# First attention: rows of maxima through the spare bank, and last blocks that end without a transfer

## The chip, the cores and the metric

The kernel runs on the eight cores of one Trainium2 chip. Each core takes one image of the batch, with a program of its own and no traffic between them. The metric is the time on the device of the slowest core, in microseconds (us). On each core five engines run their own instruction streams and meet at semaphores: TensorE (PE in the profile, its weight loads PEld), VectorE (DVE), ScalarE (ACT), GpSimd (POOL) and SyncE (SP). Matmuls write to PSUM, which has eight banks of 128x512 fp32.

## The reference

Four layers on x of shape (8, 64, 64, 64), 4096 pixels an image. The layers with attention are 0, 1 and 3, here called the first, second and third; layer 2 is two binary convolutions between the second and the third.

```python
# layer 0
xq = fq_act(x, s_in)                       # clip(round(x/s)) * s
q, k, v = conv1x1(xq, wq, bq), conv1x1(xq, wk, bk), conv1x1(xq, wv, bv)    # 32 channels each
z = softmax(q^T k, over k) v
z = fq_act(z, s_in)
x = fq_act(xq + conv1x1(z, wp, bp), s_out)
# layer 1
similarity = exp(-(|q|^2 + |k|^2 - 2 q k) / (2 sigma^2));  x = x + softmax(similarity) v
# layer 3
scores = f^T g;  beta = softmax(scores, over the first index);  x = gamma * h beta + x
```

Layers 0 and 3 need the maximum of every row of scores before the exponential.

## The kernel before

Each attention works on 4 blocks of 1024 queries (BLOCKS) by 32 chunks of 128 keys (CHUNKS): a step is one chunk of one block, and the program is laid out in slots, one step a slot, from a table of start slots. In a slot of the first attention TensorE makes two matmuls of scores (line 1054, into banks 0 to 2 in turn), ScalarE takes two exponentials (line 892) into one of six buffers of probs, and TensorE weighs the chunk of two slots before (line 1083, values by probs, into ps_o). Each engine walks the slots in order, so that what stands ahead of an instruction on its engine holds it up.

The softmax also needs the sum of probs over all chunks. This adding is dealt out by chunk: TENSOR_CHUNKS go to TensorE as four more matmuls with ones; VECTOR_CHUNKS are added by VectorE into sum_v (line 1514); QUEUE_CHUNKS are added by transfers that GpSimd issues with an adding write into sum_v (lines 711, 713), in up to two chains, each transfer waiting for the one before; all others, POOL_CHUNKS, are added by GpSimd into sum_p (line 693). At the end of a block TensorE adds up the partial sums (line 1083 in the first attention, 1120 in the third). A buffer of probs comes free when it is weighed and added; the exponential of a chunk waits for the buffer of six chunks before.

The shift by the maximum is folded into the scores. Per query the maxima come from matmuls (line 1196) into a ring of three banks (3 and the two of ps_m), each read by a VectorE reduction (line 1265). While block j runs, the 64 maxima of block j+1 are made, and the first of block j+2 follow from three slots before the end of block j. When block j+1's are complete, VectorE and GpSimd find the greatest (own_parts), and in the slot in which chunk 30 is scored TensorE turns them into rows (eight matmuls, line 963) in the two banks of ps_m; in the next slot, ahead of the exponentials of chunk 31, ScalarE copies these rows to q (line 877). The scores of the next block wait for this copy (rows_taken).

ps_d is the spare bank (SPARE). During blocks 1 to 3 of the first attention it carries the end of the first layer and the start of the second for the block before: wp (out of z, line 1022), qk (line 926), v (line 955), rows (line 963). GpSimd does the quantising for it: z (lines 638, 640 and 627 to 631 on 128x256, once for each block) and the end (five operations on 128x512, lines 627 to 631), between its sums.

In the last block of the third attention denominators() collects the sums as soon as chunk 31's exponentials are there; the kernel ends soon after.

Of the kernel before, what the change touches and what calls it, by code (L numbers as in the profile page):

```python
# [29 lines left out]
ACT = mybir.ActivationFunctionType  # L30
# [44 lines left out]
def chunks_where(taken):  # L75
    return [c for c in range(CHUNKS) if taken(c)]


TENSOR_CHUNKS = {0: [[10, 20, 30, 31]] + [[4, 10, 12, 20, 29, 30, 31]] * (BLOCKS - 2) + [[5, 30, 31]],
                 1: [chunks_where(lambda c: c >= 10 and c % 3 == 2 or c >= CHUNKS - 2)]  # L80
                 + [chunks_where(lambda c: c >= 10 and c % 3 == 1 or c >= CHUNKS - 2)] * (BLOCKS - 1),
                 3: [[16, 29, 30, 31]] * (BLOCKS - 1) + [[29, 30, 31]]}

VECTOR_CHUNKS = {0: [[]] * (BLOCKS - 1) + [chunks_where(lambda c: c % 2 == 0 and c < CHUNKS - 2)],
                 1: [[0, 2, 3, 5, 6, 7, 8, 15, 16]] + [[]] * (BLOCKS - 1),
# [5 lines left out]

def chained(L, j, chain):

    if L == 1 or j == BLOCKS - 1 and chain:
        return []
    first = QUEUE_START[L] if j < BLOCKS - 1 else 7
    return chunks_where(lambda c: first <= c < CHUNKS - 4 and c % (2 * CHAINS) == (3, 1)[chain])


QUEUE_CHUNKS = {L: [[chained(L, j, chain) for chain in range(CHAINS)] for j in range(BLOCKS)] for L in LAYERS}  # L100
# [234 lines left out]
def program(nc, a_x, a_wall, a_fq, a_conv, a_convn, a_vec, a_cst, out):  # L335
    ctx = ExitStack()
    with ctx:
# [414 lines left out]
        def _(act):  # L752
# [120 lines left out]
            for slot in range(SLOTS):  # L873
                if slot in SHIFT and SHIFT[slot][0] == 0:
                    L, j = SHIFT[slot]
                    act.wait_ge(rows_ready[L], j + 1)
                    act.activation(q[L][PARTS:P, j * BLOCK:(j + 1) * BLOCK],  # L877
                                   ps_m[PARTS:P, :, :].rearrange("p a b -> p (a b)"), ACT.Copy).then_inc(rows_taken[L], 1)
                now = attention_step(slot)
                if now:  # L880
                    L, g = now
                    if L == 1:
                        if g >= 4:

                            act.wait_ge(probs_ready[1], (g - 4) // 2 + 1)
                        act.wait_ge(scores_ready[1], g + 1)
                        act.activation(sim[:, g % 4, :], s_tile(g), ACT.Exp).then_inc(sim_ready, 1)  # L887
                    else:
                        free_probs(L, g)
                        for t in range(2):  # L890
                            act.wait_ge(scores_ready[L], 2 * g + t + 1)
                            act.activation(probs_of(L, g)[:, bank(t)], landing(score_bank(L, g, t)), ACT.Exp)\  # L892
                                .then_inc(probs_ready[L], 1)
                before = attention_step(slot, 2)
                if before and before[0] == 1 and before[1] % 2 == 0:
                    second_exp(before[1])
                for L in (0, 3):
                    take_weighted(act, act_copy, slot, L)
                if slot:
                    for t in TASKS[slot - 1]:  # L900
                        task(*t)
                for L, j, i in MAXIMA[slot]:
                    if j == 0:
                        find_excess(L, i)

        @block.tensor
        def _(pe):
# [119 lines left out]
            def score(L, g):  # L1027
# [2 lines left out]
                    into(2 * (g % 2), 2 * (g % 2) + 1)  # L1030
                if c == 0:

                    pe.wait_ge(rows_taken[L], (4 if L == 1 else 1) * (j + 1))
                if g == 0 and L != 1:

                    pe.wait_ge(pool_ready, KEYS_STEP)
# [176 lines left out]
            for slot in range(SLOTS):  # L1213
                now = attention_step(slot)
                if now:
                    score(*now)
                if slot in ROWS_OF_MAXIMA:
                    L, j = ROWS_OF_MAXIMA[slot]
                    into(MAX_BANK, MAX_BANK + 1)
                    pe.wait_ge(own_ready[L], j + 1)  # L1220
                    for h in range(2):

                        if L == 3:
                            mm = as_rows(own_parts[3], ps_m[D * h:D * (h + 1), 0, :], h)
                            reader[MAX_BANK] = (rows_taken[3], j + 1)
                        else:
                            mm = as_rows(own_parts[0], ps_m[PARTS:P, h, :], h)
                            reader[MAX_BANK + h] = (rows_taken[0], j + 1)
                    mm.then_inc(rows_ready[L], 1)
                for of in MAXIMA[slot][:1]:  # L1230
                    maximum(*of)
                for L in LAYERS:
                    before = attention_step(slot, WEIGH_LAG[L])
                    if before and before[0] == L:
                        weigh(*before)
                    for after, what in ((0, denominators), (SPREAD_LAG, spread_inverses)) if L else ():
                        done = slot - START[L] - DEN_LAG[L] - after
                        if done % CHUNKS == 0 and 0 < done // CHUNKS <= BLOCKS:
                            if what is spread_inverses or done // CHUNKS < BLOCKS:
                                what(L, done // CHUNKS - 1)  # L1240
                for of in MAXIMA[slot][1:]:
                    maximum(*of)
                for t in TASKS[slot]:
                    task(*t)
# [411 lines left out]
```

## Time and profile before

| | |
|---|---|
| median of 3 runs | 855.18 us (853.91 to 856.22) |
| the profiled execution | 855.46 us, span 853.7 us on core 1 |
| spans of the cores | 845.9 to 853.7 us |
| first attention, blocks 0 to 3 (core 1) | about 64 to 300 us |
| second attention | about 300 to 547 us |
| third attention | about 604 to 853.7 us |
| busy | PE 91%, ACT 71%, POOL 71%, DVE 59% |

The busy shares are means over stages with different limits, and a busy PE is not one at its peak. A row of the timeline gives the start, the duration, the engine, the line and the tiles; the bracket behind it gives the idle time just before and what ended it.

### The profile page before, as it was taken

What the parts mean: (1) busy time and instruction counts of PE and PEld (TensorE: products, weight loads), DVE (VectorE), ACT (ScalarE), POOL (GpSimd) and SP (SyncE); (2) the same over time, 40 slices, a digit from 0 to 9 for tenths busy, and PEclk for the clock granted to TensorE, in tenths of its full rate; (3) what the DMA queues carried; (4) which work ended last, traced back from release to release, by engine and by line L of the source; (5) the groups of instructions that cost most, each with busy time, mean ns of one, the idle gap of its engine ahead of it and who ended that gap; (6) DMA issues with size and microseconds to landing.
All of it is one profiled execution on the core that took longest, in us unless ns stands there. A gap on an engine that the chain in (4) does not pass through costs nothing.

```text
span 853.7 us, 12983 instructions; the slowest of 8 cores (845.9 to 853.7 us)
## 1 busy us (share of the span) xinstructions
PE 776.4 (91%) x4832; PEld 224.1 (26%) x4832; DVE 500.9 (59%) x735; ACT 603.1 (71%) x853; POOL 609.4 (71%) x420
## 2 busy tenths in 40 slices
PE   4879999999998989999999999767989999989997
PEld 1233333333332322221122221332222222222221
DVE  6768858758725446049330030255678979888363
ACT  2556656666686689999999999365646756667673
POOL 8606869759769557869889799470028978799595
PEclk9788999999999799999999999996559999999999
DMA  4103834925822400000000000000003918548243
GB/s 134 44 13 91 158 74 107 181 54 121 171 51 70 98 1 20 0 1 1 1 1 0 1 1 1 1 1 1 0 1 99 173 50 174 111 110 169 51 87 66
DMA packets 18639, 53.12 MB, mean 62 GB/s; under 512 B 3216, under 2 KB 5904, under 8 KB 18576
## 3 DMA queue, kind: packets, MB, share of 16 engines
q0 software_dynamic: 12528, 45.62, 25.9%
q1 hardware_dynamic: 6048, 6.67, 2.8%
q8 instruction: 38, 0.62, 0.3%
q14 instruction: 25, 0.20, 0.1%
HBM read 2.86 MB, written 1.05 MB: 5 GB/s over the span
## 4 chain that ended last, share of the span: by engine, by line
PE 64%; issue 10%; ACT 10%; DVE 7%; POOL 7%; DMA 2%; ACTq 0%; SPq 0%; DVEq 0%; POOLq 0%
PE ps_o L1107 20%; PE ps_s L1054 11%; PE ps_o L1083 8%; PE ps_m L1196 6%; POOL sum_p L693 4%; PE ps_s L1196 4%; ACT probs L867 3%; PE ps_d L1120 3%; ACT sim L887 2%; PE ps_d L955 1%; DMA sum_v<-probs 1%; ACT probs L892 1%; PE ps_s L1172 1%; PE ps_d L1149 1%; PE ps_s L1173 1%
## 5 line engine op out<-in xcount | busy, mean ns | idle before, releaser
L693 POOL TENSOR_TENSOR sum_p<-sum_p,probs 128x1024 f32<-128x1024 f32 x169 | 421.3, 2493 | 39.9 <-ACT probs L892 20.9
L892 ACT ACTIVATE probs<-ps_s 128x512 f32<-128x512 f32 x512 | 276.9, 596 | 147.9 <-PE ps_s L1054 137.1
L1107 PE MATMUL ps_o<-probs,values 128*64 128x512 f32 x1024 | 278.5, 623 | 13.2 <-ACT probs L867 9.0
L1265 DVE TENSOR_REDUCE maxes<-ps_m 128x1 f32<-128x512 f32 x252 | 167.9, 686 | 36.1 <-PE ps_m L1196 32.8
L1054 PE MATMUL ps_s<-q,k 128*128 128x512 f16 x512 | 160.0, 394 | 5.2 <-ACT probs L892 4.5
L887 ACT ACTIVATE sim<-ps_s 128x1024 f32<-128x1024 f32 x128 | 130.1, 1092 | 6.8 <-PE ps_s L1054 6.6
L867 ACT ACTIVATE probs<-sim 128x2048 f32<-128x2048 f32 x64 | 126.8, 1981 | 1.6 <-PE ps_o L1107 1.5
L1265 DVE TENSOR_REDUCE maxes<-ps_s 128x1 f32<-128x512 f32 x132 | 90.7, 687 | 26.2 <-PE ps_s L1196 18.9
L1196 PE MATMUL ps_m<-k,q 96*128 96x512 f16 (+1 forms) x252 | 88.5, 398 | 6.0 <-ACT q L877 2.8
L713 POOL DMA_DIRECT2D sum_v<-probs x73 | 71.7, 989 | 23.4 <-ACT probs L892 17.1
L1083 PE MATMUL ps_o<-probs,values 128*32 128x256 f32 x1024 | 85.1, 404 | 0.3 <-ACT unnorm L754 0.3
L1107 PEld LDWEIGHTS ps_o<-probs,values 128*64 128x64 f32 x1024 | 51.4, 135 | 100.3 <-issue 56.4
L602 DVE COPY unnorm<-ps_o 128x512 f32<-128x512 f32 x4 | 2.8, 692 | 127.5 <-PE ps_d L1120 83.5
L693 POOL TENSOR_TENSOR sum_p<-probs 128x1024 f32<-128x1024 f32 x12 | 29.3, 2444 | 58.2 <-ACT probs L892 42.3
L1054 PEld LDWEIGHTS ps_s<-q,k 128*128 128x128 f16 x512 | 37.6, 99 | 122.8 <-issue 47.3
L670 POOL TENSOR_SCALAR own<-own 128x8 f32<-128x8 f32 x8 | 3.9, 483 | 84.4 <-DVE own L1379 84.4
L1514 DVE TENSOR_TENSOR sum_v<-sum_v,probs 128x1024 f32<-128x1024 f32 x26 | 50.3, 1934 | 22.7 <-ACT probs L892 14.3
L1196 PE MATMUL ps_s<-k,q 96*128 96x512 f16 (+1 forms) x132 | 52.9, 400 | 0.6 <-DVE maxes L1265 0.4
L1054 PE MATMUL ps_s<-k,q 32*128 32x512 f16 x256 | 51.9, 392 | 1.3 <-ACT probs L892 1.3
L1196 PEld LDWEIGHTS ps_m<-k,q 96*128 96x128 f16 (+1 forms) x252 | 21.2, 95 | 79.2 <-DVE maxes L1265 63.9
L1260 DVE CUSTOM_DVE_ANT_0 sim<-ps_s,sim 128x512 f32<-128x512 f32 x44 | 30.1, 692 | 13.4 <-ACT sim L843 11.1
L843 ACT ACTIVATE sim<-ps_s 128x512 f32<-128x512 f32 x44 | 26.2, 597 | 13.9 <-PE ps_s L1178 7.1
(212 smaller groups left out, 740.2 us busy)
## 6 DMA issues: line engine op xcount, KB each, us to landing
sum_v<-probs POOLq DMA_DIRECT2D x87, 512.0 KB, 4.7
xin<-in_x SPq DMA_DIRECT2D x4, 256.0 KB, 8.0
out<-x SPq DMA_DIRECT2D x4, 256.0 KB, 3.5
q<-high SPq DMA_DIRECT2D x28, 32.0 KB, 2.0
k<-high SPq DMA_DIRECT2D x28, 32.0 KB, 1.9
x<-in_convn SPq DMA_DIRECT2D x1, 576.0 KB, 9.0
q<-low SPq DMA_DIRECT2D x14, 32.0 KB, 1.9
k<-low SPq DMA_DIRECT2D x14, 32.0 KB, 1.9
```

Source lines behind the costliest of these rows:

```text
L693: tt(total[:, :], other, probs_of(L, g), ALU.add).then_inc(pool_sum[L], 1)
L713: pool.dma_start(total, probs_of(L, g), accum_op=ALU.add).then_inc(queue_sum[L][chain], 16)
L867: act.activation(probs[:, to:to + 2, :], sim[:, at:at + 2, :], ACT.Exp).then_inc(probs_ready[1], 1)
L887: act.activation(sim[:, g % 4, :], s_tile(g), ACT.Exp).then_inc(sim_ready, 1)
L892: act.activation(probs_of(L, g)[:, bank(t)], landing(score_bank(L, g, t)), ACT.Exp)\
L1054: mm = pe.matmul(ps_s[:, at, :], keys, queries, start=True, stop=True)
L1083: mm = pe.matmul(ps_o[D * a:D * (a + 1), col:col + width], left, right[:, a * width:(a + 1) * width], start=(c == 0 and n == 0), stop=(las ...
L1107: mm = pe.matmul(ps_o[half(t), :], values[L][:, c, :], probs_of(L, g)[:, bank(t)], start=(c == 0), stop=(c == CHUNKS - 1))
L1196: pe.matmul(landing(at), left, right, start=True, stop=True).then_inc(max_ready[L], 1)
L1260: dve.tensor_tensor_reduce(excess(i), landing(pair_banks(i)[0]), excess(i), 1.0, LEAST, ALU.add, ALU.max, maxes[:, at:at + 1]).then_inc(ma ...
L1265: dve.tensor_reduce(maxes[:, at:at + 1], landing(max_bank(L, i)), AX.X, ALU.max).then_inc(max_taken[L], 1)
L1514: tt(total, other, probs_of(L, g), ALU.add).then_inc(vector_sum[L], 1)
```

## The change

```diff
-TENSOR_CHUNKS = {0: [[10, 20, 30, 31]] + [[4, 10, 12, 20, 29, 30, 31]] * (BLOCKS - 2) + [[5, 30, 31]],
+TENSOR_CHUNKS = {0: [[10, 20, 30, 31]] + [[4, 10, 12, 20, 29, 30, 31]] * (BLOCKS - 2) + [[5, 7, 11, 13, 27, 30, 31]],
...
-                 3: [[16, 29, 30, 31]] * (BLOCKS - 1) + [[29, 30, 31]]}
+                 3: [[16, 29, 30, 31]] * (BLOCKS - 1) + [[27, 29, 30, 31]]}
...
-    if L == 1 or j == BLOCKS - 1 and chain:
+    last_block = j == BLOCKS - 1
+    if L == 1 or last_block and (L == 0 or chain):
         return []
-    first = QUEUE_START[L] if j < BLOCKS - 1 else 7
-    return chunks_where(lambda c: first <= c < CHUNKS - 4 and c % (2 * CHAINS) == (3, 1)[chain])
+    first, end = (7, CHUNKS - 8) if last_block else (QUEUE_START[L], CHUNKS - 4)
+    return chunks_where(lambda c: first <= c < end and c % (2 * CHAINS) == (3, 1)[chain])
...
-                    act.activation(q[L][PARTS:P, j * BLOCK:(j + 1) * BLOCK],
-                                   ps_m[PARTS:P, :, :].rearrange("p a b -> p (a b)"), ACT.Copy).then_inc(rows_taken[L], 1)
+                    for t in range(2):
+                        act_copy(q[0][PARTS:P, pixels(j, t)], ps_d[D * t:D * (t + 1), :]).then_inc(rows_taken[0], 1)
...
-                    pe.wait_ge(rows_taken[L], (4 if L == 1 else 1) * (j + 1))
+                    pe.wait_ge(rows_taken[L], {0: 2, 1: 4, 3: 1}[L] * (j + 1))
...
-                    into(MAX_BANK, MAX_BANK + 1)
+                    into(*(SPARE,) if L == 0 else (MAX_BANK, MAX_BANK + 1))
...
-                            mm = as_rows(own_parts[0], ps_m[PARTS:P, h, :], h)
-                            reader[MAX_BANK + h] = (rows_taken[0], j + 1)
+                            mm = as_rows(own_parts[0], ps_d[D * h:D * (h + 1), :], h)
+                            reader[SPARE] = (rows_taken[0], 2 * (j + 1))
```

Three things. In the first attention the rows of maxima are written to the spare bank, one half below the other, and ScalarE copies them out in two copies of 32x512 in place of one of 32x1024. In its last block there is no transfer: of the chunks 7, 11, 15, 19, 23 and 27 that were added by transfers, 7, 11 and 27 go to TensorE, which also takes 13 from GpSimd, and 15, 19 and 23 go to GpSimd; TensorE no longer adds up a sum of transfers at the block's end. In the last block of the third attention chunk 27 goes from the transfers to TensorE, so that the last transfer is that of chunk 23.

TensorE at the end of block 0 of the first attention, with the semaphores waited for: the scores of chunk 30, the rows of maxima (own_parts), maxima (k,q) and the weighing of a chunk. Before:

```order
L1054 MATMUL ps_s<-q,k 128x512 [waits probs_ready_0] x2
L963 MATMUL ps_m<-ident,own_parts 32x128 [waits own_ready_0,max_taken_0]
L963 MATMUL ps_m<-ident,own_parts 32x128 x7
L1196 MATMUL ps_m<-k,q 128x512 [waits rows_taken_0]
L1083 MATMUL ps_o<-probs,values 32x256 [waits probs_ready_0]
L1083 MATMUL ps_o<-probs,values 32x256 x3
L1196 MATMUL ps_s<-k,q 128x512 [waits max_taken_0]
L1196 MATMUL ps_m<-k,q 128x512 [waits rows_taken_0]
```

And in the changed kernel:

```order
L1055 MATMUL ps_s<-q,k 128x512 [waits probs_ready_0] x2
L964 MATMUL ps_d<-ident,own_parts 32x128 [waits own_ready_0,rows_taken_0]
L964 MATMUL ps_d<-ident,own_parts 32x128 x7
L1197 MATMUL ps_m<-k,q 128x512 [waits max_taken_0]
L1084 MATMUL ps_o<-probs,values 32x256 [waits probs_ready_0]
L1084 MATMUL ps_o<-probs,values 32x256 x3
L1197 MATMUL ps_s<-k,q 128x512 [waits max_taken_0]
L1197 MATMUL ps_m<-k,q 128x512 [waits max_taken_0]
```

The order is the same; the rows no longer wait for the readings of maxima (max_taken), and the maxima behind them no longer for the copy of the rows (rows_taken).

GpSimd in the last block of the first attention, from the last operation of z on: sums (sum_p), transfers (DMA), and the quantising of the end (t and x). Before:

```order
L631 TENSOR_TENSOR z<-z,t 128x256 [waits pool_step]
L711 DMA sum_v<-probs 128x1024 [waits probs_ready_0,pv_done_0]
L693 TENSOR_TENSOR sum_p<-sum_p,probs 128x1024 [waits probs_ready_0,pool_sum_0]
L713 DMA sum_v<-probs 128x1024 [waits probs_ready_0,queue_sum_0_0]
L627 TENSOR_SCALAR t<-x,vec 128x512 [waits end_ready]
...
L631 TENSOR_TENSOR x<-x,t 128x512 [waits pool_step]
L693 TENSOR_TENSOR sum_p<-sum_p,probs 128x1024 [waits probs_ready_0,pool_sum_0]
L713 DMA sum_v<-probs 128x1024 [waits probs_ready_0,queue_sum_0_0]
L693 TENSOR_TENSOR sum_p<-sum_p,probs 128x1024 [waits probs_ready_0,pool_sum_0]
```

And in the changed kernel:

```order
L632 TENSOR_TENSOR z<-z,t 128x256 [waits pool_step]
L694 TENSOR_TENSOR sum_p<-sum_p,probs 128x1024 [waits probs_ready_0,pool_sum_0]
L628 TENSOR_SCALAR t<-x,vec 128x512 [waits end_ready]
...
L632 TENSOR_TENSOR x<-x,t 128x512 [waits pool_step]
L694 TENSOR_TENSOR sum_p<-sum_p,probs 128x1024 [waits probs_ready_0,pool_sum_0] x7
```

Ahead of the quantising two transfers are gone; behind it stand seven sums in a row (chunks 15, 17, 19, 21, 23, 25 and 29), where five sums (13, 17, 21, 25, 29) and four transfers took turns.

## Rows read from the trace of the kernel before

**Rows 1.** Cores: span and mean granted TensorE clock of each.

```profile
core 1: 853.7 us, clock 0.938
...
core 4: 847.1 us, clock 0.950
```

**Rows 2.** Timeline, core 1, ends of blocks 0 and 1 of the first attention.

```profile
114.40 0.61 PE L963 MATMUL ps_m<-ident,own_parts 128*32 128x128 f16 x8 [0.40 <-DVE maxes L1265]
...
115.04 1.02 ACT L877 ACTIVATE q<-ps_m 32x1024 f16<-32x1024 f32 x1
...
116.11 0.39 PE L1196 MATMUL ps_m<-k,q 96*128 96x512 f16 x1 [1.11 <-ACT q L877]
...
118.54 1.09 ACT L892 ACTIVATE probs<-ps_s 128x512 f32<-128x512 f32 x2 [2.48 <-PE ps_s L1054]
...
176.48 1.02 ACT L877 ACTIVATE q<-ps_m 32x1024 f16<-32x1024 f32 x1
```

**Rows 3.** Timeline, core 1, a copy of 32x512 by ScalarE.

```profile
249.41 0.59 ACT L754 ACTIVATE q<-ps_d 32x512 f16<-32x512 f32 x1
```

**Rows 4.** Timeline, core 4, the copies of the rows.

```profile
115.36 1.02 ACT L877 ACTIVATE q<-ps_m 32x1024 f16<-32x1024 f32 x1
...
175.22 1.02 ACT L877 ACTIVATE q<-ps_m 32x1024 f16<-32x1024 f32 x1
```

**Rows 5.** Timeline, core 1, last block of the first attention.

```profile
259.32 1.10 PE L1022 MATMUL ps_d<-z,wall 128*128 128x256 f32 x4 [1.10 <-POOL z L631]
...
261.86 7.72 ACT L892 ACTIVATE probs<-ps_s 128x512 f32<-128x512 f32 x14
...
263.04 0.98 POOL L627 TENSOR_SCALAR t<-x,vec 128x512 f32<-128x512 f32 x1
...
270.73 3.32 POOL L693 TENSOR_TENSOR sum_p<-sum_p,probs 128x1024 f32<-128x1024 f32 x1
...
274.13 2.06 ACT L892 ACTIVATE probs<-ps_s 128x512 f32<-128x512 f32 x4 [4.54 <-POOL sum_p L693]
...
278.72 2.06 ACT L892 ACTIVATE probs<-ps_s 128x512 f32<-128x512 f32 x4 [1.96 <-DMA sum_v<-probs]
...
285.63 1.08 ACT L892 ACTIVATE probs<-ps_s 128x512 f32<-128x512 f32 x2 [0.61 <-PE ps_s L1054]
...
287.61 1.09 ACT L892 ACTIVATE probs<-ps_s 128x512 f32<-128x512 f32 x2 [0.89 <-PE ps_s L1054]
...
288.40 1.16 PE L955 MATMUL ps_d<-wall,x 64*128 64x128 f32 x8
...
293.49 3.16 ACT L892 ACTIVATE probs<-ps_s 128x512 f32<-128x512 f32 x6
```

**Rows 6.** Windows, core 1: us, busy (x instructions) by engine, PEclk, DMA share, GB/s.

```profile
117.10:120.50 3.40, 3.40 (x14) 0.80 (x14) 2.12 (x4) 1.09 (x2) 2.47 (x2) 0.50 0.25 48
...
274.10:287.80 13.70, 12.57 (x59) 3.63 (x59) 3.44 (x4) 7.33 (x15) 7.27 (x5) 0.50 0.61 124
...
601.80:642.80 41.00, 37.49 (x105) 10.05 (x104) 27.24 (x70) 22.09 (x39) 5.77 (x6) 0.50 0.00 1
```

**Rows 7.** Timeline, core 1, third attention's last block: sums of GpSimd and VectorE.

```profile
799.23 2.36 POOL L693 TENSOR_TENSOR sum_p<-probs 128x1024 f32<-128x1024 f32 x1 [5.59 <-ACT probs L892]
...
804.82 1.23 DVE L1514 TENSOR_TENSOR sum_v<-probs 128x1024 f32<-128x1024 f32 x1 [13.35 <-PE ps_d L1120]
...
822.79 5.95 POOL L693 TENSOR_TENSOR sum_p<-sum_p,probs 128x1024 f32<-128x1024 f32 x2
```

**Rows 8.** Timeline, core 1, the end of the kernel.

```profile
840.89 0.86 POOL L713 DMA_DIRECT2D sum_v<-probs  x1
...
843.64 0.61 PE L1120 MATMUL ps_d<-sum_v,ones 128*32 128x256 f32 x8
...
845.51 0.64 PE L1120 MATMUL ps_d<-sum_v,ones 128*32 128x256 f32 x8 [1.25 <-DMA sum_v<-probs]
...
845.96 0.61 PE L1120 MATMUL ps_d<-sum_p,ones 128*32 128x256 f32 x8
```

More of the change, by code:

```diff
@@ L875, in _ @@
                     L, j = SHIFT[slot]
-                    act.wait_ge(rows_ready[L], j + 1)
-                    act.activation(q[L][PARTS:P, j * BLOCK:(j + 1) * BLOCK],
-                                   ps_m[PARTS:P, :, :].rearrange("p a b -> p (a b)"), ACT.Copy).then_inc(rows_taken[L], 1)
+                    act.wait_ge(rows_ready[0], j + 1)
+                    for t in range(2):
+                        act_copy(q[0][PARTS:P, pixels(j, t)], ps_d[D * t:D * (t + 1), :]).then_inc(rows_taken[0], 1)
                 now = attention_step(slot)
```

## The prediction

> **What bounds the kernel now.** I read the cores first, then the windows by stage, then the timeline of the places where the change acts, and for each wait there who ended it. The cores differ: core 1 sets the time with the lowest mean clock, core 4 is 6.6 us shorter [rows 1]. So what a stage costs has to be read with the clock that it was granted.
>
> The first attention runs 32 chunks per block in step: TensorE makes scores, ScalarE takes exponentials, TensorE weighs. Undisturbed, seven chunks pass ScalarE in 7.72 us, 1.10 a chunk [rows 5]. The change touches three places that depart from this pace.
>
> Place one, the ends of blocks 0 and 1. TensorE turns the maxima into rows. That waits 0.40 us for a VectorE reading of the same banks, ScalarE then copies the rows out in 1.02 us, and TensorE's next maximum waits 1.11 us for this copy, because it wants one of the two banks. The exponentials of chunk 31 follow after 2.48 us of idle ScalarE. Block 1 ends in the same way at 176.48 [rows 2]. All engines that matter stand in this wait.
>
> Place two, the last block of the first attention. GpSimd has its quantising (five operations, 263.04 to 270.7) before the sum of chunk 13. This sum takes 3.32 us, and the exponential of chunk 19, which wants that buffer, waits 4.54 us. Two chunks later the same happens with a transfer: 1.96 us [rows 5]. And TensorE's clock is at half from 274.1 to 287.8 [rows 6], where a chunk takes 1.98 us (285.63 to 287.61) instead of 1.10 [rows 5]. The block's exponentials end at 293.49 + 3.16 = 296.65.
>
> Place three, the end of the kernel: four matmuls wait 1.25 us for the transfer of chunk 27, which GpSimd issues at 840.89, after its sums of the chunks before [rows 8].
>
> **The change part by part.** *Rows through the spare bank.* At the ends of blocks 0 and 1 the 0.40 and the 1.11 us go: 1.51 us of TensorE each. The upper bound is ScalarE's: two copies of 32x512 take 2 x 0.59 = 1.18 us (the nearest row is one from the same bank, [rows 3]), so 0.16 more than now; chunk 31 could start at 115.04 + 1.18 = 116.22 instead of 118.54, 2.3 us sooner. Between the two stands TensorE's own work; I take 1.8, nearer to TensorE's own idle time, for it must issue the same three maxima and one weighing first. At block 2 the maxima are over before the rows, nothing waits, and the copies cost 0.16 us; at the first block the scores wait for the copies anyway. Together I put these two at nothing (bounds -0.3 and +0.3). The spare bank is next asked for by the rows of the second attention one slot later, behind a score, maxima and a weighing, so that the copies are over; if they are not, it costs at most their 1.18 us.
>
> The clock comes with it. On core 1 the copies at the ends of blocks 0 and 1 are 176.48 - 115.04 = 61.44 us apart, on core 4 175.22 - 115.36 = 59.86 us [rows 2, 4]. Right behind the wait core 1 is at half clock, at 0.50 from 117.1 to 120.5 [rows 6]; core 4, with the same wait, has the higher mean clock [rows 1]. A fall thus costs 1.6 us, there is one behind each of the two waits, and I count half of it back: 0.8 each (bounds 0 and 1.6). Sum of this part: 2 x 1.8 + 2 x 0.8 = 5.2 us.
>
> *Last block without transfers.* Six transfers go from GpSimd's queue (chunks 7, 11, 15, 19, 23, 27). TensorE takes 7, 11, 13 and 27, GpSimd 15, 19 and 23 and gives 13 away: nine sums instead of seven. Each chunk on TensorE is four matmuls, 0.45 us (845.51 to 845.96, [rows 8]); that of chunk 7 lies in the 1.10 us for which TensorE waits for z [rows 5], those of 11 and 13 ahead of a wait for GpSimd, that of 27 is paid for by the chain that need not be added at the end. I cost them at nothing; without cover they are 1.3 us.
>
> What does the block run into instead? GpSimd adds chunk 9 at once after z, from about 259.1 (TensorE's wait for z ends at 259.32, [rows 5]), so it ends at 261.5; its quantising takes 7.7 us as now and ends at 269.2, 1.5 us sooner. Chunk 19 waits for nothing then. But six sums stand in a row (15 to 25), and exponential 31 needs the last. A sum takes GpSimd 2.36 us alone, VectorE 1.23 us alone, and in the third attention, where both add, two of GpSimd's and one of VectorE's take 5.95 us together, which is 2 x 2.36 + 1.23 [rows 7]: they take turns. In the new block there is one of VectorE's to each of GpSimd's, 3.6 us for two chunks. So chunk 25 is added at 269.2 + 6 x 2.36 + 5 x 1.23 = 289.5, and the exponentials end 1.1 later at 290.6: **6.0 us** sooner.
>
> The other bound is the clock. TensorE would idle much in this regime, and I expect a stretch at half clock again. At full pace the block would end at 271.6 (chunk 19 done) + 12 x 1.10 + 2 x 1.1 for the values (the row at 288.40, [rows 5]) = 287.0; each us at half clock costs 1 - 1.10/1.98 = 0.44 us, so 13.7 us of it cost 6.1 and the end is 293.1: 3.6 us sooner. I take 4.5, between the two.
>
> *Chunk 27 of the third attention on TensorE.* The additions at 843.64 are followed by those that wait for the transfer at 845.51, 1.87 us later instead of 0.45, so 1.42 us are lost now [rows 8]. The transfer before this one (chunk 23) is long there, and GpSimd's last sum starts earlier, with no issue before it. Four matmuls (0.45) come in at chunk 27, which TensorE pays in full, as it runs there without a gap. 1.42 - 0.45 = 1.0 us, bounds 0.8 (the next wait is for GpSimd's sum) and 1.4 (the four lie in a wait).
>
> **Sum.** 5.2 + 4.5 + 1.0 = 10.7 us. The profiled execution took 855.46 us (span 853.7), so 844.8; the median of the runs is 0.3 lower, so **844.5 us**.
>
> The Trainium skill, "SBUF — State Buffer", section "SBUF: two separate sides", says that VectorE and GpSimd share one pair of ports as an exclusive lock, which a VectorE operation with two SBUF inputs also needs against a GpSimd operation that reads SBUF. This speaks against the change, as it moves adding from transfers, which need no such turn, to GpSimd. The trace agrees (5.95 us for what takes 2.36, 2.36 and 1.23 alone). By the rule the last block gives what the sum has; without it the block would give the figure of the first rival.
>
> **Rivals.** *A, nobody takes turns and the clock stays.* The block then ends at 287.0, 9.6 us sooner; the boundaries give 2 x (2.3 + 1.6) = 7.8, the tail 1.0: 18.4 us, 837 us. Against it: the 5.95 us [rows 7].
>
> *B, the clock takes it back.* Everything moves as written, but TensorE, waiting for GpSimd at every second chunk, stays at half clock for some 20 us of the last block (cost 9 us, end at 296, gain 0.6), and the falls behind the boundaries stay: 2 x 1.5 + 0.6 + 1.0 = 4.6 us, 851 us. For it: the present block fell to half after its wait, and the stage at 601.8 stayed there for 41 us [rows 6].
>
> *C, absorbed.* The boundaries gain nothing lasting, because VectorE's readings of the maxima catch up with the same delay, and the last block is held by GpSimd: within 2.6 us of now.
>
> *D, slower.* The place is the last block of the first attention. If the clock falls at the wait for z (258.6) already and stays at half as long as the 41 us of [rows 6], the cost is 41 x 0.44 = 18.0 us on the end at 287.0, so 305.0, 8.4 us later than now; less 5.2 and 1.0 that is 2.2 to 3 us slower, some 858 us. It decides from a stretch of 36 us on. Against it: now the clock outlives the same wait for z and only falls behind the longer wait at 274.1.
>
> **How the numbers follow.** Forecast (841 to 848) 0.50; A (835 to 841) 0.14; B (848 to 852.6) 0.22; C 0.10; D 0.04. The range that leaves out no more than 2 in 10 is 838 to 850.5: all of the forecast, two thirds of A, and three quarters of B. Faster by over 0.3% (2.6 us), which is about what a measurement of this kernel can tell from no change, is forecast, A and B: 0.86. Within it 0.10, slower 0.04. One more thing is in the range: which core is slowest, and what clock it draws in the later stages, can change by chance.
>
> **What would show it.** In the profile of the changed kernel: no wait of a maximum for the copy at the ends of blocks 0 and 1, and chunk 31 of the block right behind the copies; no clock fall there. In the last block no 4.54 us wait at chunk 19, GpSimd's sums 15 to 25 back to back at 2.4 to 3.6 us each, ScalarE waiting for GpSimd at odd chunks from 23 on; if these sums take 2.4 with VectorE adding beside them, the taking of turns is wrong. A stretch of half clock somewhere from 270 to 290. At the end no wait for a transfer. I would be wrong if the first attention is not shorter by 7 to 13 us on core 1, or if the sums show no wait and the block still takes as long.

## The result, and the profile after

The changed kernel takes 842.91 us (median of 4 runs, 840.8 to 844.69), the kernel before 855.64 us (4 runs), a ratio of 0.9862 with a 95% interval of 0.9841 to 0.9883. It is 12.7 us faster; 10.7 had been forecast, 844.5 us against a range of 838 to 850.5. The profiled execution took 840.80 us, its span 838.2 us, against 853.7 before. A few executions of some of the programs, in which the cores of one die were granted a lower clock and took longer, are left out of all times here and below.

The cores, span and mean granted clock, after (before: [rows 1]):

```profile
core 1: 838.2 us, clock 0.950
...
core 4: 835.1 us, clock 0.954
```

Core 1 is the slowest again, so its two profiles can be laid side by side. The marks are the starts of ScalarE's copies of the rows, of its copy of the last block's sums, and of VectorE's reciprocals at the end of the second attention and of the kernel.

| stretch, us | core 1 before | core 1 after | core 4 before | core 4 after |
|---|---|---|---|---|
| first copy of rows | 62.83 | 64.47 | 63.38 | 62.60 |
| to the copy at the end of block 0 | 52.21 | 52.23 | 51.98 | 52.05 |
| to that at the end of block 1 | 61.44 | 58.02 | 59.86 | 58.02 |
| to that at the end of block 2 | 62.75 | 59.30 | 61.11 | 59.30 |
| last block, to the copy of the sums | 62.07 | 55.38 | 61.84 | 55.37 |
| second attention | 244.03 | 244.07 | 244.26 | 244.12 |
| convolutions and third attention | 301.31 | 297.67 | 297.69 | 296.67 |

On core 1 the differences add up to the span: +1.64 + 0.02 - 3.42 - 3.45 - 6.69 + 0.04 - 3.64 = -15.50 us, and 838.2 - 853.7 = -15.5. The gains of blocks 1, 2 and 3 are the change's, as the experiments below show. Of the last row's 3.64 us the last block of the kernel gives 1.21 (from the reciprocal of block 2 to that of block 3: 40.67 before, 39.46 after); the other 2.4 go with the clock: between these marks core 1 is at half clock for some 55 us, before for some 61. The start of +1.64 lies ahead of everything that was changed.

The end of block 0, timeline of core 1 after; beside [rows 2]:

```profile
115.61 0.41 PE L964 MATMUL ps_d<-ident,own_parts 128*32 128x128 f16 x8
...
115.96 0.39 PE L1197 MATMUL ps_m<-k,q 96*128 96x512 f16 x1
...
116.70 1.19 ACT L755 ACTIVATE q<-ps_d 32x512 f16<-32x512 f32 x2
...
117.91 1.09 ACT L893 ACTIVATE probs<-ps_s 128x512 f32<-128x512 f32 x2
```

The rows wait for no reading, the next maximum follows 0.35 us behind them, and the exponentials of chunk 31 stand right behind the two copies, 1.21 us after their start; before they came 3.50 us after it (115.04 to 118.54). Of these 2.3 us the chunks behind it give back some, as they wait for TensorE's scores; 1.8 remain.

The last block, timeline of core 1 after; beside [rows 5]:

```profile
255.53 3.30 ACT L893 ACTIVATE probs<-ps_s 128x512 f32<-128x512 f32 x6 [1.66 <-PE ps_s L1055]
...
263.31 3.12 ACT L893 ACTIVATE probs<-ps_s 128x512 f32<-128x512 f32 x6 [0.28 <-PE ps_s L1055]
267.47 1.09 ACT L893 ACTIVATE probs<-ps_s 128x512 f32<-128x512 f32 x2 [1.05 <-PE ps_s L1055]
...
280.72 2.07 ACT L893 ACTIVATE probs<-ps_s 128x512 f32<-128x512 f32 x4 [0.53 <-POOL sum_p L694]
284.02 1.08 ACT L893 ACTIVATE probs<-ps_s 128x512 f32<-128x512 f32 x2 [1.24 <-POOL sum_p L694]
...
263.88 23.37 POOL L694 TENSOR_TENSOR sum_p<-sum_p,probs 128x1024 f32<-128x1024 f32 x7
```

The six exponentials at 263.31 are those of chunks 17 to 19: the waits of 4.54 and 1.96 us are gone. GpSimd adds without a gap for 23.37 us, 3.34 a sum, and ScalarE waits for it twice, at chunks 29 and 31. Windows of core 1 after, the stretch behind the copies and that of the seven sums; beside [rows 6]:

```profile
117.10:120.50 3.40, 3.40 (x33) 1.15 (x31) 3.10 (x5) 2.94 (x6) 3.32 (x2) 1.00 0.80 151
264.00:288.00 24.00, 22.05 (x201) 7.89 (x204) 17.02 (x12) 18.07 (x36) 23.37 (x10) 1.00 0.07 18
```

The granted clock is 1.00 in both, where it was 0.50. At the end of the kernel, timeline of core 1 after; beside [rows 8]:

```profile
828.28 1.50 PE L1121 MATMUL ps_d<-probs,ones 128*32 128x256 f32 x24
829.60 1.05 PE L1121 MATMUL ps_d<-sum_v,ones 128*32 128x256 f32 x16
830.46 0.61 PE L1121 MATMUL ps_d<-sum_p,ones 128*32 128x256 f32 x8
```

A matmul on fp32 stands twice in the trace, so the four of an addition are eight there. The additions follow each other in 0.43 us, with no wait for a transfer or for GpSimd.

### The profile page after: what moved, and what is told of

It reads as the page before. It is cut to its first block, busy times and chain, and to the rows that moved or that the text cites. A ratio compares the mean times of both kernels' runs of the same rounds, so it can differ in the third digit from the quotient of the medians.

```text
span 838.2 us, 13040 instructions; the slowest of 8 cores (833.8 to 838.2 us)
## 1 busy us (share of the span) xinstructions
PE 765.9 (91%) x4864; PEld 221.0 (26%) x4864; DVE 502.4 (60%) x735; ACT 603.3 (72%) x857; POOL 613.3 (73%) x415
## 3 DMA queue, kind: packets, MB, share of 16 engines
HBM read 2.86 MB, written 1.05 MB: 5 GB/s over the span
## 4 chain that ended last, share of the span: by engine, by line
PE 65%; ACT 10%; issue 10%; DVE 8%; POOL 6%; DMA 1%; ACTq 0%; SPq 0%; DVEq 0%; POOLq 0%
PE ps_o L1108 21%; PE ps_s L1055 11%; PE ps_o L1084 8%; PE ps_m L1197 6%; POOL sum_p L694 4%; PE ps_s L1197 4%; ACT probs L868 3%; PE ps_d L1121 3%; ACT sim L888 2%; ACT probs L893 1%; PE ps_s L1173 1%; PE ps_s L1174 1%; DVE sim L1261 1%; PE ps_d L1150 1%; PE ps_d L956 1%
## 5 line engine op out<-in xcount | busy, mean ns | idle before, releaser
L694 POOL TENSOR_TENSOR sum_p<-sum_p,probs 128x1024 f32<-128x1024 f32 x171 | 429.0, 2509 | 36.9 <-ACT probs L893 17.6
L1055 PE MATMUL ps_s<-q,k 128*128 128x512 f16 x512 | 156.7, 387 | 4.2 <-ACT probs L893 2.9
L1084 PE MATMUL ps_o<-probs,values 128*32 128x256 f32 x1024 | 82.0, 392 | 0.3 <-ACT unnorm L755 0.3
L714 POOL DMA_DIRECT2D sum_v<-probs x67 | 65.2, 982 | 17.6 <-ACT probs L893 13.0
```

Of the source, the lines that this page charges most:

```text
L694: tt(total[:, :], other, probs_of(L, g), ALU.add).then_inc(pool_sum[L], 1)
L714: pool.dma_start(total, probs_of(L, g), accum_op=ALU.add).then_inc(queue_sum[L][chain], 16)
L1055: mm = pe.matmul(ps_s[:, at, :], keys, queries, start=True, stop=True)
L1084: mm = pe.matmul(ps_o[D * a:D * (a + 1), col:col + width], left, right[:, a * width:(a + 1) * width], start=(c == 0 and n == 0), stop=(las ...
```

## The experiments

The times alone can't divide 12.7 us: intervals are some 2 to 3 us wide to each side. The stretches of the table above can, as they repeat within 0.1 us where the clock is the same. So each experiment is read by them, on all eight cores.

**One part at a time: the rows.** The changed kernel with the chunk tables of before:

```diff
-TENSOR_CHUNKS = {0: [[10, 20, 30, 31]] + [[4, 10, 12, 20, 29, 30, 31]] * (BLOCKS - 2) + [[5, 7, 11, 13, 27, 30, 31]],
+TENSOR_CHUNKS = {0: [[10, 20, 30, 31]] + [[4, 10, 12, 20, 29, 30, 31]] * (BLOCKS - 2) + [[5, 30, 31]],
...
-                 3: [[16, 29, 30, 31]] * (BLOCKS - 1) + [[27, 29, 30, 31]]}
+                 3: [[16, 29, 30, 31]] * (BLOCKS - 1) + [[29, 30, 31]]}
...
-    if L == 1 or last_block and (L == 0 or chain):
+    if L == 1 or j == BLOCKS - 1 and chain:
...
-    first, end = (7, CHUNKS - 8) if last_block else (QUEUE_START[L], CHUNKS - 4)
-    return chunks_where(lambda c: first <= c < end and c % (2 * CHAINS) == (3, 1)[chain])
+    first = QUEUE_START[L] if j < BLOCKS - 1 else 7
+    return chunks_where(lambda c: first <= c < CHUNKS - 4 and c % (2 * CHAINS) == (3, 1)[chain])
```

> Only the rows of maxima through the spare bank, chunk tables as in the kernel before. My theory (the wait of 1.5 us at the ends of blocks 0 and 1 is real loss, and on some cores it draws a clock fall of 1.6 us behind it): from the copy of the rows of block 0 to that of block 1 58.0 us on every core (before: 61.44 on core 1, 59.86 on core 4), from block 1 to block 2 59.3 us, no granted clock below 1.00 right behind the copies; the last block as before, 61.8 us from the copy to ScalarE's copy of the sums, and the wait of 4.5 us at chunk 19 still there. Time 849.5 to 852, since the slowest core loses its two falls as well. Rival (the falls are chance and not due to the wait): 58.0 us on some cores and 59.6 on others, time about 852. Rival (VectorE's readings catch up with the delay): under 0.5 us gained per block, time within 0.3% of before.

It took 849.2 us (median of four runs, a little under the 849.5 expected), 0.9926 of before (0.9900 to 0.9952). From copy to copy it is 58.02 and 59.3 us on all eight cores (58.02 or 58.03, 59.30 or 59.31), where the kernel before has 59.86 and 61.1 on five cores and 61.44 and 62.7 on three. So the wait alone cost 1.84 and 1.81 us, and each fall of the clock behind it 1.6 more; with the wait gone no core falls. Window of core 4 behind its copy at 116.29:

```profile
117.00:120.40 3.40, 3.40 (x33) 1.09 (x31) 2.98 (x5) 2.66 (x5) 3.32 (x2) 1.00 0.71 135
```

Both rivals are out. In the other runs of kernels with the rows as before (the next two, and the one with only chunk 13 moved) 2, 4 and 4 of the eight cores have the falls; in the five others that have the new rows, and in the two profiles of the changed kernel, none of eight.

The wait at chunk 19 is there (4.39 us on cores 4 and 6, for GpSimd's sum), and a stretch of half clock follows it on every core, a short one on four and a long one on four. The last block was expected to take 61.8 us; it takes 58.6 to 59.1 on the four with the short stretch and 62.1 on the others. Windows of core 4, then of core 6:

```profile
268.90:272.30 3.40, 3.10 (x19) 0.64 (x19) 1.08 (x2) 2.29 (x5) 2.80 (x2) 0.51 0.81 154
```

```profile
268.70:282.40 13.70, 12.62 (x62) 3.65 (x62) 3.44 (x4) 7.40 (x15) 7.29 (x5) 0.50 0.63 125
```

The last block takes 58.91 us on core 4 and 62.05 on core 6, the two with nearly the same waits: 10.3 us more at half clock cost 3.1 us, 0.30 us each. The forecast had priced such a microsecond at 0.44. The short falls behind the copies do cost about that: 1.6 us for 3.4, 0.46 each.

**One part at a time: the last block.** The kernel before, with TENSOR_CHUNKS[0] of the changed kernel and no transfers in that block:

```diff
-TENSOR_CHUNKS = {0: [[10, 20, 30, 31]] + [[4, 10, 12, 20, 29, 30, 31]] * (BLOCKS - 2) + [[5, 30, 31]],
+TENSOR_CHUNKS = {0: [[10, 20, 30, 31]] + [[4, 10, 12, 20, 29, 30, 31]] * (BLOCKS - 2) + [[5, 7, 11, 13, 27, 30, 31]],
...
-    if L == 1 or j == BLOCKS - 1 and chain:
+    if L == 1 or j == BLOCKS - 1 and (L == 0 or chain):
```

> Only the last block of the first attention without transfers, rows of maxima as before. My theory: the falls and waits at the ends of blocks 0 and 1 are as before (59.9 or 61.4 us), the last block takes 55.4 us from the copy of the rows to ScalarE's copy of the sums (before 62.07 on core 1), GpSimd's seven sums behind the quantising take 23.4 us in a row, the granted clock is 1.00 there. Time 848.5 to 850. With the rows alone this adds up to what the whole change gives less 1.0. Rival (the two parts need each other, for instance because the clock only stays when both waits are gone): a stretch of half clock again in the last block and 58 to 60 us for it, time about 852.

847.95 us (median of three runs, a little under the 848.5 expected), 0.9912 of before (0.9882 to 0.9942). The last block takes 55.26 to 55.32 us on six cores; on cores 4 and 5, which fall to half clock at its very end, 56.8 and 56.7. The seven sums take 23.3 us. Blocks 1 and 2 are as before, with falls on cores 2 and 7. The two parts don't need each other: 55.3 us here, with the falls behind the old waits on core 7 (window below), and 55.4 in the full change. The 0.1 us between them fits the two copies of the rows, which stand in this stretch and take ScalarE 0.16 us more than the one.

```profile
119.50:122.90 3.40, 3.40 (x15) 0.81 (x14) 2.20 (x4) 1.09 (x2) 2.25 (x1) 0.50 0.16 30
260.00:294.00 34.00, 31.41 (x286) 10.86 (x286) 23.71 (x16) 25.85 (x50) 33.09 (x15) 1.00 0.05 13
```

**One part at a time: the tail.**

```diff
-                 3: [[16, 29, 30, 31]] * (BLOCKS - 1) + [[29, 30, 31]]}
+                 3: [[16, 29, 30, 31]] * (BLOCKS - 1) + [[27, 29, 30, 31]]}
...
-    return chunks_where(lambda c: first <= c < CHUNKS - 4 and c % (2 * CHAINS) == (3, 1)[chain])
+    end = CHUNKS - 8 if L == 3 and j == BLOCKS - 1 else CHUNKS - 4
+    return chunks_where(lambda c: first <= c < end and c % (2 * CHAINS) == (3, 1)[chain])
```

> Only chunk 27 of the third attention's last block on TensorE, all else as before. My theory: TensorE's additions of the two sums of VectorE and of the transfers follow each other in 0.45 us (before 1.87), the four matmuls at chunk 27 cost 0.45 or less, the end of the kernel comes 1.0 to 1.4 us sooner after the scores of chunk 24. Time 854.5, which the times can't tell from no change. Rival (GpSimd's last sum ends last now): the wait moves to the additions of sum_p, gain under 0.5 us.

A ratio of 1.0002 (0.9983 to 1.0020): the times don't tell it from no change, as expected. In its trace, on core 4, the sixteen matmuls of both sums start at 843.57 and those of GpSimd's at 844.43, 0.43 us for each four (eight in the trace), without a wait:

```profile
839.02 0.64 PE L1121 MATMUL ps_d<-probs,ones 128*32 128x256 f32 x8
...
843.57 1.05 PE L1121 MATMUL ps_d<-sum_v,ones 128*32 128x256 f32 x16
...
844.43 0.61 PE L1121 MATMUL ps_d<-sum_p,ones 128*32 128x256 f32 x8
```

The last block of the kernel, reciprocal to reciprocal, takes 39.45 to 39.70 us here and 39.4 to 39.5 in both profiles of the changed kernel. With the old tail it takes 40.66 to 40.72 on seven cores of the kernel before and 40.14 on one, 40.04 to 40.12 in the last-block experiment, 40.07 to 40.72 with the rows alone and 40.66 to 41.96 in the run with only chunk 13 moved. But one run with the new tail, that without TensorE's extra additions (below), has 39.80 to 40.86: its third attention is the changed kernel's, and ScalarE waits longer there for the last transfer. Core 2 of that run, then core 2 of the changed kernel:

```profile
824.26 2.06 ACT L893 ACTIVATE probs<-ps_s 128x512 f32<-128x512 f32 x4 [2.45 <-DMA sum_v<-probs]
```

```profile
824.02 1.09 ACT L893 ACTIVATE probs<-ps_s 128x512 f32<-128x512 f32 x2 [0.79 <-DMA sum_v<-probs]
```

So the gain is about 1.0 us against most profiles of before, 0.3 to 0.7 where the waits for the transfers ahead of it are short in the old kernel, and it can be lost to them in the new one.

**Do GpSimd and VectorE take turns?** The changed kernel, leaving out VectorE's sums of chunks 14 to 28 in the first attention's last block. This run and the four after it have a single time each and are read by their stretches alone.

```diff
-VECTOR_CHUNKS = {0: [[]] * (BLOCKS - 1) + [chunks_where(lambda c: c % 2 == 0 and c < CHUNKS - 2)],
+VECTOR_CHUNKS = {0: [[]] * (BLOCKS - 1) + [chunks_where(lambda c: c % 2 == 0 and c < 14)],
...
-                    if c not in VECTOR_CHUNKS[L][j] and c not in TENSOR_CHUNKS[L][j] and c not in sum(QUEUE_CHUNKS[L][j], [])]
+                    if c not in VECTOR_CHUNKS[L][j] and c not in TENSOR_CHUNKS[L][j] and c not in sum(QUEUE_CHUNKS[L][j], [])
+                    and not (L == 0 and j == BLOCKS - 1 and c % 2 == 0 and 14 <= c < CHUNKS - 2)]
```

> The changed kernel without VectorE's sums of chunks 14 to 28 of the last block of the first attention; these eight chunks are left out of the softmax's sum there. It tells whether GpSimd's sums are slow because VectorE adds beside them. My theory (they take turns): GpSimd's seven sums take 2.36 us each wherever they follow each other, 16.5 us in all busy instead of 23.4, ScalarE no longer waits for GpSimd (1.8 us now), and the block is held by TensorE and ScalarE: 53.6 us from the copy of the rows instead of 55.4. Rival (the sums are slow for a reason of their own, such as the traffic of the transfers or TensorE's reading): 3.3 us each as now, block 55.4 us.

GpSimd's sums on core 7, timeline:

```profile
263.02 9.66 POOL L695 TENSOR_TENSOR sum_p<-sum_p,probs 128x1024 f32<-128x1024 f32 x4
273.37 4.80 POOL L695 TENSOR_TENSOR sum_p<-sum_p,probs 128x1024 f32<-128x1024 f32 x2 [0.69 <-ACT probs L894]
281.27 2.37 POOL L695 TENSOR_TENSOR sum_p<-sum_p,probs 128x1024 f32<-128x1024 f32 x1 [3.09 <-ACT probs L894]
```

Four take 9.66 us, two 4.80, one 2.37: 2.4 us each, against 3.34 with VectorE adding beside them, and now GpSimd waits for ScalarE. The block takes 53.8 us on all cores (53.6 forecast). The rival is out: the sums are slow because of VectorE's. VectorE is held up as well: beside GpSimd's seven sums in the changed kernel (core 1) its own take up to 3.06 us instead of 1.23. The turns cost the changed kernel 55.4 - 53.8 = 1.6 us. Strict turns would give 7 x 2.36 + 6 x 1.23 = 23.9 us with the six of VectorE's sums that start and end in this stretch; 23.37 are measured.

**Chunk 13 back on GpSimd**, the changed kernel otherwise:

```diff
-TENSOR_CHUNKS = {0: [[10, 20, 30, 31]] + [[4, 10, 12, 20, 29, 30, 31]] * (BLOCKS - 2) + [[5, 7, 11, 13, 27, 30, 31]],
+TENSOR_CHUNKS = {0: [[10, 20, 30, 31]] + [[4, 10, 12, 20, 29, 30, 31]] * (BLOCKS - 2) + [[5, 7, 11, 27, 30, 31]],
```

> The changed kernel, but chunk 13 of the first attention's last block stays with GpSimd: eight sums behind the quantising instead of seven. My theory (GpSimd, in turns with VectorE, now bounds the end of this block): the row of sums takes 3.3 us more, ScalarE waits for GpSimd already at chunk 19 and then at most odd chunks, and the block takes 2 to 3 us more, 57.4 to 58.4 us from the copy of the rows to the copy of the sums (now 55.4). If such waits are what draws the half clock, there is a stretch of it behind chunk 19 and the block takes 59 or more. Rival (the transfers were the trouble, one sum more or less is hidden): 55.4 to 55.8.

57.59 to 57.62 us on all cores, 2.2 more, as the theory has it: eight sums take 25.6 us and ScalarE waits at chunk 19 and later. From its timeline on core 6:

```profile
265.88 2.07 ACT L893 ACTIVATE probs<-ps_s 128x512 f32<-128x512 f32 x4 [2.35 <-POOL sum_p L694]
269.18 2.07 ACT L893 ACTIVATE probs<-ps_s 128x512 f32<-128x512 f32 x4 [0.66 <-POOL sum_p L694]
```

The second half of the expectation failed: with a wait of 2.35 us no core falls to half clock in this block. Window of core 6:

```profile
262.40:288.10 25.70, 21.46 (x187) 7.45 (x186) 20.19 (x12) 17.47 (x35) 25.15 (x10) 1.00 0.07 17
```

**Only chunk 13 moved**, the kernel before otherwise, with all its transfers:

```diff
-TENSOR_CHUNKS = {0: [[10, 20, 30, 31]] + [[4, 10, 12, 20, 29, 30, 31]] * (BLOCKS - 2) + [[5, 30, 31]],
+TENSOR_CHUNKS = {0: [[10, 20, 30, 31]] + [[4, 10, 12, 20, 29, 30, 31]] * (BLOCKS - 2) + [[5, 13, 30, 31]],
```

> The kernel before, in which only chunk 13 of the first attention's last block goes from GpSimd to TensorE; all six transfers stay, rows as before. My theory (both the late sum and the late transfers hold ScalarE): no wait at chunk 19, but one of about 2 us at chunk 21 for the transfer of chunk 15, which GpSimd can only issue after its quantising, and smaller ones behind it; 58 to 59.5 us from the copy of the rows to the copy of the sums (before 62.1 with a long stretch of half clock, 58.9 on core 0 with a short one). Rival (the one sum of chunk 13 is all that matters): 55.4 us, as with the whole change.

58.6 to 59.3 us on seven cores, 60.4 on core 6. The wait at chunk 19 is gone and the one at chunk 21 has grown; on core 1:

```profile
278.73 2.07 ACT L892 ACTIVATE probs<-ps_s 128x512 f32<-128x512 f32 x4 [2.52 <-DMA sum_v<-probs]
```

and right behind it, from the windows of the same core:

```profile
279.90:286.70 6.80, 6.80 (x37) 2.58 (x30) 1.56 (x2) 3.35 (x7) 3.21 (x2) 0.50 0.62 127
```

All eight cores have such a stretch, of 6.8 us on seven and of 10.2 on core 6. So it isn't the sum of chunk 13 alone: either half of the edit takes away part of the time, and only both together leave neither a long wait nor the half clock.

**What TensorE's extra additions cost.** The changed kernel without those of chunks 7, 11, 13 and 27 of that block:

```diff
-                if c in TENSOR_CHUNKS[0][j]:
+                if c in TENSOR_CHUNKS[0][j] and not (j == BLOCKS - 1 and c in (7, 11, 13, 27)):
```

> The changed kernel without TensorE's additions of chunks 7, 11, 13 and 27 in the first attention's last block (these four are left out of the softmax's sum there). It prices the cover that the prediction named for them. My theory: 0 to 0.5 us less, 54.9 to 55.4 us from the copy of the rows to the copy of the sums, because GpSimd sets the end of the block. Rival (TensorE bounds the block and pays each): 4 x 0.43 = 1.7 us less, 53.7 us.

55.13 to 55.17 us on six cores (56.6 on the two that fall at the block's end), 0.2 less than with them. Uncovered they would be 1.7; the cover that the forecast named is there.

**One sum less for GpSimd.** The changed kernel with chunk 23 on TensorE too:

```diff
-TENSOR_CHUNKS = {0: [[10, 20, 30, 31]] + [[4, 10, 12, 20, 29, 30, 31]] * (BLOCKS - 2) + [[5, 7, 11, 13, 27, 30, 31]],
+TENSOR_CHUNKS = {0: [[10, 20, 30, 31]] + [[4, 10, 12, 20, 29, 30, 31]] * (BLOCKS - 2) + [[5, 7, 11, 13, 23, 27, 30, 31]],
```

> The changed kernel, with chunk 23 of the first attention's last block on TensorE as well: six sums behind the quantising. My theory: ScalarE's two waits for GpSimd at chunks 29 and 31 (0.53 and 1.24 us) go, TensorE pays 0.43 us, so the block is 1.2 to 1.4 us shorter, 54.0 to 54.2 us from the copy of the rows to the copy of the sums. Rival (the waits for GpSimd are replaced by waits for TensorE in full): 55.4 us or more.

54.24 to 54.27 us on all cores, 1.1 less, a little under the 1.2 to 1.4 expected. GpSimd's five sums take 16.76 us, and it waits for ScalarE before the last one:

```profile
263.30 16.76 POOL L694 TENSOR_TENSOR sum_p<-sum_p,probs 128x1024 f32<-128x1024 f32 x5
281.16 2.37 POOL L694 TENSOR_TENSOR sum_p<-sum_p,probs 128x1024 f32<-128x1024 f32 x1 [1.10 <-ACT probs L893]
```

So in the changed kernel GpSimd was the bound at the end of this block, by 1.1 us, and in this version it is not.

**The changed kernel again, and a version meant to beat it**, on the same chip. The second has the edit above and, in the third attention's last block, chunk 19 on TensorE:

```diff
-                 3: [[16, 29, 30, 31]] * (BLOCKS - 1) + [[27, 29, 30, 31]]}
+                 3: [[16, 29, 30, 31]] * (BLOCKS - 1) + [[19, 27, 29, 30, 31]]}
...
-    return chunks_where(lambda c: first <= c < end and c % (2 * CHAINS) == (3, 1)[chain])
+    return chunks_where(lambda c: first <= c < end and c % (2 * CHAINS) == (3, 1)[chain] and not (last_block and c == 19))
```

> The changed kernel once more, beside the next one on the same chip. 58.0, 59.3 and 55.4 us for blocks 1 to 3 of the first attention on every core (between the copies of the rows, and from the last one to the copy of the sums). Time 841 to 844.5, 1.2% to 1.6% below before. Which core is slowest and by how much is set behind the first attention, by how long TensorE stays at half clock from about 555 to 640 us and whether it falls again later.

> A version meant to beat both: the changed kernel with chunk 23 of the first attention's last block on TensorE (1.1 us shorter in the run before), and with chunk 19 of the third attention's last block on TensorE instead of by a transfer. My theory: the wait of ScalarE for that transfer at chunk 25 (1.64 us in the changed kernel) goes, TensorE pays 0.43 us, and GpSimd has one issue less; together 2 us less than the changed kernel, 839 to 842.5, which the times can hardly tell; the block of the first attention takes 54.25 us on every core. Rival (the third attention's last block is held by GpSimd's sums, in turns with VectorE's, and the wait only moves to one of them): 1 us less at most.

The changed kernel: 844.0 us, 0.9868 of before (0.9842 to 0.9894), the stretches as before: 58.02, 59.3, and 55.4 us on four cores, 56.9 on the four that fall to half clock at the block's end. The new version: 842.14 us, 0.9847 (0.9823 to 0.9871). Its median is 1.8 us lower, but the intervals overlap, so the times don't show it to be faster; the trace shows 54.25 us on every core instead of 55.4 or 56.9, and in the third attention's last block 39.24 to 39.30 us instead of 39.41 to 39.45. So the second edit gave 0.2 us and not the 1.2 expected. The wait of 1.65 us at chunk 25 is gone, but those for the transfers of chunks 15 and 23, at chunks 21 and 29, grew from 0.45 and 0.78 us (core 0) to 0.99 and 1.50: the wait moved, as in the rival, but to transfers and not to GpSimd's sums. Its timeline on core 0:

```profile
815.80 2.23 ACT L893 ACTIVATE probs<-ps_s 128x512 f32<-128x512 f32 x4 [0.99 <-DMA sum_v<-probs]
...
827.51 0.60 ACT L893 ACTIVATE probs<-ps_s 128x512 f32<-128x512 f32 x1 [1.50 <-DMA sum_v<-probs]
```

## Why the prediction came out as it did

**The ends of blocks 0 and 1: right.** 1.8 us each was forecast from bounds of 1.5 and 2.3; 1.84 and 1.81 are measured on the cores without a fall, and the rows-only kernel has them by itself. Block 2 and the first block were put at nothing: the first stretch is 52.23 against 52.21 us on core 1. The rows of the second attention, which now share the bank one slot later, don't show: it takes 244.07 us against 244.03.

**The falls behind them: undersized.** I counted 0.8 us each, half of the 1.6 that the comparison of cores 1 and 4 gave. The full 1.6 came back (3.42 and 3.45 us on core 1, with the wait). The step that failed is "I count half of it back": it weighed whether the fall hung on the wait, and the rows-only kernel shows that it did, with no such fall on any of eight cores. Since the slowest core had both, this was worth 1.6 us of the result.

**The last block: the mechanism right, the clock wrong.** I took 4.5 us between 6.0 (GpSimd bound, in turns with VectorE) and 3.6 (a stretch of half clock as well); core 1 gained 6.7. Until the end of the exponentials, from the copy of the rows, it is 51.08 us after (234.02 to 285.10) against 57.42 before (239.23 to 296.65): 6.3, so the bound of 6.0 was met within 0.4. The other 0.35 us lie behind the exponentials, where TensorE no longer adds the sum of transfers. What failed is "I expect a stretch at half clock again": the granted clock is 1.00 over the seven sums. Its price was off too for a long stretch, 0.44 us for each microsecond where the rows-only kernel shows 0.30; the forecast took the ratio of two chunk times. A reason, not tested, would be that in part of such a stretch ScalarE or GpSimd is waited for whatever TensorE's clock.

That also shifts how the gain of this block is to be told. In the profile of before, core 0 has the same waits as core 1 at chunks 19 and 21 (4.55 and 1.88 us), but only 3.4 us at half clock and not 13.7, and takes 58.85 us and not 62.07. So of the 6.7 us of core 1 some 3.2 are the longer stretch of half clock, and 3.5 the waits together with the first 3.4 us at half clock. ScalarE's waits alone add up to more, 4.54 + 1.96 gone and 0.53 + 1.24 come, 4.7 us net, but new ones for TensorE's scores stand between them, 1.05 us at 267.47. The run with chunk 13 kept, where 2.35 us of wait at chunk 19 remain and no half clock, still has 4.5 of the 6.7. In the forecast the waits carried the gain and the clock was to take some of it away.

**Where GpSimd binds: right in kind, later in place.** ScalarE was to wait at odd chunks from 23 on; it waits at 29 and 31 only. The 5.95 us of [rows 7], read as turns, gave 3.6 us for a pair; 3.34 is measured. The Trainium skill ("SBUF — State Buffer", "SBUF: two separate sides") says that a VectorE instruction with two inputs from SBUF and a GpSimd instruction that reads SBUF need the same pair of ports, and that the first holds it for its whole length. The trace agrees: GpSimd's sums take 3.34 us beside VectorE's, and 2.4 with those left out.

**The tail: right on core 1.** 1.0 us forecast, 1.21 on core 1, about 1.0 against most profiles, with exceptions to both sides.

**The additions on TensorE: right.** Nothing was counted, 0.2 us measured.

**The rivals.** A (no turns, and the clock stays) had one of its two halves right, the clock. B (the clock takes it back) and D (slower, by a long stretch of half clock) rested on a fall in a block that waits for GpSimd; neither came, not even in the run with the longer waits. C is out with the rows-only kernel. On core 1 what the change did comes to 3.4 + 3.5 + 6.7 + 1.2 = 14.8 us, but the time is that of the slowest core of each run, and cores without the falls gained 1.8 + 1.8 + 6.5 + about 1 = 11.1; the 12.7 us between the medians lie between the two. That the median came within 2 us of the forecast hides two misses of the same sign, 1.6 us in the falls and 2.2 in the last block. The prediction's own sign, a first attention shorter by 7 to 13 us on core 1, is just passed if one counts from the first copy of the rows: 13.5 us. From the start of the kernel to the copy of the sums it is 301.30 - 289.40 = 11.9 us, as core 1 starts 1.6 us later.

## What to carry to other kernels

When several engines wait in one chain for a copy out of a shared bank, moving the hand-over to a bank that nobody else wants can gain the whole wait of the engine in the middle, 1.8 us here each time for a wait of 1.5, and on some cores nearly as much again in clock. Before adding work to GpSimd beside VectorE, add up both engines' adding time and not the longer one: two engines that take turns are one resource. Here that sum became the bound at the block's end, by 1.1 us, and the edit still paid, as what it removed was larger. Compare stretches between the same two instructions on all cores, since effects of 0.2 us show there that a median of runs with 2 us of interval can't show.

## What the runs showed of the hardware

A wait of the same length is followed by half clock on some cores and not on others: behind the copies of the rows 2 to 4 cores of 8, behind the wait of 4.4 us at chunk 19 all 8, for 3.4 us on four and 13.7 on four. In the run with chunk 13 kept, ScalarE's wait of 2.35 us at chunk 19 was followed by a fall on no core, and in the run with only chunk 13 moved, one of 2.52 us at chunk 21 by a fall on all eight. By these alone, with the 2.48 us of [rows 2] between them, the length of ScalarE's wait could decide. But core 7 of the changed kernel falls at the block's end (below), where ScalarE's last two waits ahead of the fall are of 1.23 and 0.73 us. What decides, such as how TensorE is loaded ahead of the wait, was not taken apart, so the cause stays open.

At the end of the changed block some cores fall, one of eight in the first profile of the changed kernel and four in the second, and the block takes 1.5 us more (56.9 instead of 55.4). Of this 0.8 us comes back: on these cores the second attention takes 243.3 us, on most others, which have a fall at its start, 244.1. On core 7 of the changed kernel, window:

```profile
284.60:288.00 3.40, 3.40 (x30) 1.00 (x26) 0.00 (x0) 1.73 (x2) 2.44 (x7) 0.50 0.00 0
```

After the second attention the same instructions take 295.0 to 301.9 us by core in the two profiles of the changed kernel, and this goes with the granted clock. Windows of that stretch in the second profile, core 2, then core 6, the slowest:

```profile
534.20:829.20 295.00, 264.82 (x1618) 75.03 (x1620) 209.44 (x324) 186.84 (x327) 194.39 (x121) 0.92 0.36 76
```

```profile
532.30:834.30 302.00, 273.75 (x1618) 76.97 (x1620) 209.59 (x325) 186.97 (x327) 194.54 (x121) 0.89 0.35 75
```

VectorE, ScalarE and GpSimd are busy for the same time within 0.2 us; TensorE is busy 9 us longer. This spread of 7 us is wider than half of the change's gain, and it does much to set which core is slowest.
